# One unrolled program for a state-space, attention and mixture-of-experts layer, with constant waits and overlapping stages

### What is the reference?

```python
h = state_space(x, log_dt, B_ri, inv_A_real, A_imag, 512)          # (16, 256, 512)

def attn(x):                                                       # causal, rotary q and k
    q, k, v = x @ wq.T, x @ wk.T, x @ wv.T
    p = softmax(mask(rope(q) @ rope(k).T * scale))
    return (p @ v) @ wo.T

def ffn(x):
    topk_idx, topk_w = router(x, router_w, e_bias)                 # 3 of 8 groups, then 4 of 32 experts
    slots_token, slots_w = sort_into_slots(topk_idx, topk_w)       # 160 slots for each expert
    Xp = x[slots_token].reshape(E, C, d)
    Y = einsum('eci,eid->ecd', silu(Xp @ W_gate) * (Xp @ W_up), W_down)
    out = zeros((T, d)).at[slots_token].add(Y.reshape(E * C, d) * slots_w[:, None])
    return out + (silu(x @ shared_gate.T) * (x @ shared_up.T)) @ shared_down.T

h = h + attn(layernorm(h))
h = h + ffn(layernorm(h))
```

### Which lines change?

The four functions now return programs for each engine, and one block runs them behind each other; loops are unrolled in Python, so every wait is for a constant and the pace semaphores are gone. Tensors of different stages share SBUF and PSUM space. Each stage has heads that the stage ahead calls:

- the state space loads attention's constants and weights, splits three of them in its tail, and normalises and transposes the first 128 rows;
- the last batch of attention loads, normalises and transposes the first feed-forward block, computes its logits, splits weights, and starts the first gate and up products;
- the feed-forward stage loads the weights of the first four experts after its third block.

In attention the DMAs write into a double `stack` directly, without `raw` and the casts. The high part of the weights is rounded by GpSimd and no longer by ScalarE. In the experts the copies into `xtok` and `ytok` are gone: the indirect transfers take their indices from `tokens`.

```diff
@@ experts, GpSimd @@
-                pool.wait_ge(x_full, e.n - R + 1 + START)
-                pool.sem_inc(pace, 1)
-                g.tensor_copy(xtok[:, k], tokens[:, e.columns()]).then_inc(xpicked, 1)
-                pool.wait_ge(xpicked, e.n + 1 + START)
-                pool.sem_inc(pace, 1)
+            if e >= R:
+                pool.wait_ge(x_full, e - R + 1)
...
-                                         bass.IndirectOffsetOnAxis(xtok[:, k, h:h + 1].bitcast(U32), 0),
+                                     bass.IndirectOffsetOnAxis(tokens[:, 2 * e + h:2 * e + h + 1].bitcast(U32), 0),
...
+        pool.wait_ge(stage.ffn.out_stored, NBLK * 16)
+        for e in range(NE):
+            add(e)
+            if e and e + R - 1 < NE:
+                gather(e + R - 1)
@@ experts, SyncE @@
+    def sp_head(sp):
+        for e in range(R):
+            load(sp, e)
...
+        sp.wait_ge(stage.ffn.slots_out, stage.ffn.all_slots)
@@ attention, fill of q and k @@
-                        sp.dma_start(raw[part * DH:(part + 1) * DH, k, h], th[h * DH:(h + 1) * DH, k].bitcast(F32)
-                                     ).then_inc(stacked, 16)
+                    sp.dma_start(stack[t.other][part * DH:(part + 1) * DH, k, h].bitcast(F32),
+                                 th[h * DH:(h + 1) * DH, k].bitcast(F32)).then_inc(stacked, 16)
-            copy(stack[0:3 * DH, k, g], raw[0:3 * DH, k, :, g]).then_inc(done, 1)
@@ attention, weights: high part on GpSimd @@
+        def round_weights(k):
+            pool.wait_ge(w_loaded[k], 16)
+            g.tensor_copy(high(k).rearrange("p c d -> p (c d)"), staged(k)).then_inc(wh_ready, 1)
@@ state space, VectorE, last four steps @@
+            if n >= NSTEP - NSLOT:
+                attn.dve_first(dve, n - (NSTEP - NSLOT))
+    def dve_first(dve, step):
+        if step == 0:
+            statistics(dve, 0, [0])
+        elif step == 1:
+            normalise(dve, 0, [0])
+            lower_w(dve, 0)
+        elif step == 2:
+            lower_w(dve, 1)
+        else:
+            lower_x(dve, FIRST, 0)
+            lower_w(dve, 2)
@@ attention, last batch: the head of feed-forward @@
+                    if t.last:
+                        ffn.pe_head(pe, g, k)
+        ffn.pe_between(pe, 0)
+        weigh(NB * NG - 1, NG - 1, 1)
+        ffn.pe_between(pe, 1)
+    def pe_head(pe, g, k):
+        if (g, k) == (1, 1):
+            turn_x(pe, 0, (0, 1))
+        if (g, k) == (2, 1):
+            turn_x(pe, 0, (2, 3))
+        if (g, k) == (3, 1):
+            logits(pe, 0)
+    def pe_between(pe, k):
+        gate_or_up(pe, 0, 0, k)
+        if k:
+            scores(pe, 0)
+            for u in range(2):
+                pe.wait_ge(tp_free[u], 3)
@@ build @@
-    state_space(nc, c_in, params, h_dram)
-    attention(nc, h_dram, wqkvo, rope_tab, ident_in, identb_in, mask_in, h2_dram)
-    feed_forward(nc, h2_dram, rw_in, bias_in, ident_in, tri_in, ones_in, iota_in, shared_w, xn_dram, table, out)
-    experts(nc, gate_in, up_in, down_in, ident_in, xn_dram, table, out)
+        stages = (ssm, attn.programs, ffn.programs, moe.programs)
+        block = ctx.enter_context(nc.Block())
...
+            for stage in stages:
+                stage.pe(pe)
```

More of the change, by code:

```diff
@@ L2 @@
 import concourse.bass as bass
+from collections import namedtuple
 from concourse import mybir
@@ L23 @@
 LO, NHI = 128, 4
[L29 to L55, removed]
-    def did(self, ins):
-        ins.then_inc(self.sem, 1)
-        self.n += 1
[L61 to L74, removed]
@@ L934 @@
 DI = 256
+NI = DI // P
 ROUTE_SCALE = 2.5
[L936 removed]
+R = 4
+TQ = 4
+TB = TQ * P
+NBLK = T // TB
 FAR = 1 << 20
[L940 to L1460 removed]
@@ new lines, with __init__, did, wait @@
+Programs = namedtuple("Programs", "sp pool act dve pe")
+class Chain:
+    def __init__(self, sem):
+        self.sem, self.n = sem, 0
+    def did(self, ins):
+        ins.then_inc(self.sem, 1)
+        self.n += 1
+    def wait(self, eng):
+        eng.wait_ge(self.sem, self.n)
+    def step(self, eng, ins):
+        self.did(ins)
+        self.wait(eng)
+def share(nc, ctx, name, *plans):
+    out, most = [], 0
+    for plan in plans:
+        with ExitStack() as own:
+            out.append([own.enter_context(nc.sbuf_tensor(*tensor)) for tensor in plan])
+        size = sum(-(-int(np.prod(shape[1:])) * (2 if dt == BF16 else 4) // 32) * 32 for _, shape, dt in plan)
+        most = max(most, size)
+    ctx.enter_context(nc.sbuf_tensor(name, [P, most // 4], F32))
+    return out
@@ new lines, with state_space, wait_rows, sp_program @@
+class Stage:
+    pass
+def state_space(nc, sem, tensors, banks, c_in, params, h_dram, attn):
+    NSLOT = 4
+    JS = JG // NSLOT
+    SEED, HALFLO = 8, LO // 2
+    NSTEP = NCHUNK * NSLOT
+    prm, dt_, ear, tmp, seed, pw, hop, q, cin, w, wa, wb, tb, turned, kout = tensors
+    sa, sbt = wa[:].rearrange("p e j a c -> p (e j a c)"), wb[:].rearrange("p e j a c -> p (e j a c)")
+    ypow, ta, psk, scaled = banks
+    prm_in, exps, dchain, pchain = sem("prm_in"), sem("exps"), sem("ssm_dve"), sem("ssm_pool")
+    y_power, y_ready, hops_ready = sem("y_power"), sem("y_ready"), sem("hops_ready")
+    c_loaded = [sem(f"c_loaded{u}") for u in range(3)]
+    q_low, slot_scaled, q_ready, w_ready = sem("q_low"), sem("slot_scaled"), sem("q_ready"), sem("cw_ready")
+    k_ready, kout_ready = sem("k_ready"), sem("kout_ready")
+    h_written = [sem(f"h_written{u}") for u in range(2)]
+    js = lambda i: slice(i * JG, (i + 1) * JG)
+    def wait_rows(eng, chunks):
+        for u in range(2):
+            eng.wait_ge(h_written[u], chunks // 2 * 128)
+    def sp_program(sp):
+        sp.dma_start(prm[:, :, :], params[:, :, :]).then_inc(prm_in, 16)
+        def load(i):
+            if i >= 3:
+                sp.wait_ge(w_ready, i - 2)
+            sp.dma_start(cin[:, i % 3], c_in[:, i]).then_inc(c_loaded[i % 3], 16)
+        for i in range(3):
+            load(i)
+        attn.sp_constants(sp)
+        for i in range(NCHUNK):
+            if i == NCHUNK - 1:
+                wait_rows(sp, NCHUNK // 2)
+                attn.sp_first_rows(sp, 0)
+            sp.wait_ge(kout_ready, (i + 1) * NSLOT)
+            for h2 in range(2):
+                for a in range(NHI):
+                    p0 = h2 * 64 + a * NB
+                    dst = h_dram.rearrange("(c j e) d -> e c j d", c=NB, e=2)[
+                        h2, :, js(i), a * LO:(a + 1) * LO]
+                    sp.dma_start(dst, kout[p0:p0 + NB, i % 2, :, :]).then_inc(h_written[i % 2], 16)
+            if i + 3 < NCHUNK:
+                load(i + 3)
+        wait_rows(sp, NCHUNK)
+    def act_program(act):
+        A = nc.scalar.activation
+        act.wait_ge(prm_in, 16)
+        A(dt_[:, :], prm[:, 0, :], ACT.Exp).then_inc(exps, 1)
+        A(ear[:, :], prm[:, 1, :], ACT.Exp).then_inc(exps, 1)
+        for k in range(3):
+            act.wait_ge(y_power, k + 1)
+            A(ypow[:, k], pw[:, 3 + k], ACT.Copy).then_inc(y_ready, 1)
+        def scale(n):
+            i, s = divmod(n, NSLOT)
+            act.wait_ge(q_low, i + 1)
+            if n >= 2:
+                act.wait_ge(q_ready, n - 1)
+            for m in range(JS):
+                j = s * JS + m
+                src = q[:, i % 3, :, j, 0:HALFLO]
+                A(scaled[n % 2][:, m], src, ACT.Copy, scale=pw[:, 6, 0, i * JG + j:i * JG + j + 1])
+                last = A(turned[:, n % 2, m], src, ACT.Copy, scale=pw[:, 6, 1, i * JG + j:i * JG + j + 1])
+            last.then_inc(slot_scaled, 1)
+        def evict(n):
+            i, s = divmod(n, NSLOT)
+            if s == 0 and i >= 2:
+                act.wait_ge(h_written[i % 2], i // 2 * 128)
+            act.wait_ge(k_ready, n + 1)
+            A(kout[:, i % 2, s * JS:(s + 1) * JS, :], psk[n % 2][:], ACT.Copy).then_inc(kout_ready, 1)
+        for n in range(NSTEP):
+            scale(n)
+            if n == NSTEP - 1:
+                attn.act_first(act)
+            if n >= 2:
+                evict(n - 2)
+        evict(NSTEP - 2)
+        evict(NSTEP - 1)
+    def dve_program(dve):
+        v = nc.vector
+        ch = Chain(dchain)
+        TT = lambda o, a, b, op: ch.did(v.tensor_tensor(o, a, b, op))
+        t = [tmp[:, k, :] for k in range(8)]
+        ch.did(v.memset(ypow[:, 3, 0, 0:1], 1.0))
+        dve.wait_ge(prm_in, 16)
+        dve.wait_ge(exps, 2)
+        ch.did(v.scalar_tensor_tensor(t[0], ear[:, :], -0.5, dt_[:, :], ALU.mult, ALU.mult))
+        ch.did(v.scalar_tensor_tensor(t[1], prm[:, 2, :], 0.5, dt_[:, :], ALU.mult, ALU.mult))
+        ch.wait(dve)
+        ch.did(v.tensor_scalar(t[2], t[0], -1.0, 1.0, ALU.mult, ALU.add))
+        ch.did(v.tensor_scalar(t[3], t[0], 1.0, None, ALU.add))
+        TT(t[4], t[1], t[1], ALU.mult)
+        ch.wait(dve)
+        TT(t[5], t[2], t[2], ALU.mult)
+        TT(t[3], t[3], t[2], ALU.mult)
+        ch.wait(dve)
+        TT(t[5], t[5], t[4], ALU.add)
+        TT(t[3], t[3], t[4], ALU.subtract)
+        ch.wait(dve)
```

(291 more changed lines are left out.)

2322 lines of the change are left out of this document (939 added, 1383 removed).

### What does the profiler show before the change?

How to read it: one execution, slowest core, us unless ns; L and a number is a source line. 1 busy time by engine, 2 the same in 40 slices (tenths; PEclk the granted TensorE clock), 3 DMA queues, 4 the chain that set the end, 5 groups by cost and what they waited for, 6 DMA issues and landing times. The chain is left out here.

```text
span 1573.0 us, 28486 instructions
## 1 busy us (share of the span) xinstructions
PE 1314.6 (84%) x8578; PEld 1052.8 (67%) x8578; DVE 1043.9 (66%) x2717; ACT 739.8 (47%) x2063; POOL 620.4 (39%) x703
## 2 busy tenths in 40 slices
PE   0773699999999999999997499999999269999885
PEld 0662477777777777777775277777776267778764
DVE  8973588888888888888885477777776322333322
ACT  1994166666666666666666223233332023333332
POOL 2981212222222222221221055555556436666654
PEclk9996889999999999999998699999999679999998
DMA  0456333333344443443431513333331186668662
GB/s 29 84 113 210 94 88 99 106 99 102 110 120 120 120 120 107 120 120 107 108 103 57 185 53 105 107 107 107 107 107 54 31 281 199 216 187 249 205 177 34
DMA packets 96863, 190.56 MB, mean 121 GB/s; under 512 B 22015, under 2 KB 39231, under 8 KB 95920
## 3 DMA queue, kind: packets, MB, share of 16 engines
q1 hardware_dynamic: 69104, 142.69, 30.5%
q0 software_dynamic: 23584, 36.80, 9.0%
q10 hardware_dynamic: 4128, 10.49, 1.8%
HBM read 105.39 MB, written 44.75 MB: 95 GB/s over the span
## 5 line engine op out<-in xcount | busy, mean ns | idle before, releaser
L566 POOL DMA_DIRECT2D raw<-tl x128 | 67.2, 531 | 348.9 <-DVE tl L674 345.7
L794 PE MATMUL pj<-wh_qkvo,xh 128*128 128x512 f32 x384 | 162.9, 424 | 18.6 <-DVE tl L674 8.9
L1090 POOL DMA_INDIRECT slot_table<-tw,slots x144 | 144.9, 1007 | 51.8 <-issue 43.8
L794 PE MATMUL pj<-wh_qkvo,xl 128*128 128x512 f32 x384 | 154.1, 401 | 0.0
L794 PE MATMUL pj<-wl_qkvo,xh 128*128 128x512 f32 x384 | 153.8, 400 | 0.0
L1702 DVE COPY xTe<-px 128x320 f32<-128x320 f32 x64 | 28.4, 486 | 176.8 <-PE px L1611 176.8
L711 DVE TENSOR_SCALAR p<-p,rden 128x128 f32<-128x128 f32 (+1 forms) x512 | 135.5, 317 | 6.8
L595 ACT ACTIVATE p<-s,nbias 128x128 f32<-128x128 f32 x256 | 90.3, 368 | 75.1 <-DVE nbias L701 75.1
L336 PE MATMUL psk<-q,w 64*64 64x128 f32 x1024 | 65.4, 277 | 61.6 <-DVE q L289 58.9
L1578 POOL DMA_INDIRECT out_h<-y,ytok x64 | 94.1, 1471 | 40.6 <-POOL ytok L1574 28.7
L336 PEld LDWEIGHTS psk<-q,w 64*64 64x64 f32 x1024 | 58.0, 135 | 68.7 <-POOLq L320 46.9
(11 more groups left out here) (233 smaller groups left out, 3816.6 us busy)
## 6 DMA issues: line engine op xcount, KB each, us to landing
raw<-th SPq DMA_DIRECT2D x256, 128.0 KB, 3.4
raw<-tl POOLq DMA_DIRECT2D x128, 128.0 KB, 3.8
wg<-in_gate SPq DMA_DIRECT2D x32, 512.0 KB, 3.9
wu<-in_up SPq DMA_DIRECT2D x32, 512.0 KB, 4.9
wd<-in_down SPq DMA_DIRECT2D x32, 512.0 KB, 4.2
x<-h_dram POOLq DMA_DIRECT2D x17, 512.0 KB, 4.0
h_dram<-kout SPq DMA_DIRECT2D x64, 128.0 KB, 3.1
hres<-h_dram SPq DMA_DIRECT2D x16, 512.0 KB, 4.3
```

The source lines that it names most:

```text
L566: g.dma_start(raw[part * DH:(part + 1) * DH, k, h], tl[h * DH:(h + 1) * DH, k]).then_inc(low_stacked, 16)
L794: last = mm(dst, a, b, start=(m == 0), stop=(m == len(parts) - 1))
L1090: g.indirect_dma_start(table[:, :], bass.IndirectOffsetOnAxis(slots[:, q, k:k + 1].bitcast(U32), 0), tw[:, q, k, :], None, bounds_check=NE ...
```

### How long did it take before?

| stretch, us | stage | length | TensorE busy | VectorE busy | GpSimd busy | TensorE clock |
|---|---|---|---|---|---|---|
| 0 to 130 | state space | 130 | 65.37 | 101.39 | 82.52 | 1.00 |
| 130 to 200 | start of attention | 70 | 32.08 | 35.77 | 13.70 | 0.67 |
| 240 to 800 | attention | 560 | 534.67 | 467.48 | 134.32 | 1.00 |
| 840 to 905 | its last batch, start of feed-forward | 65 | 36.07 | 33.26 | 1.48 | 0.74 |
| 905 to 1220 | router and shared expert | 315 | 300.73 | 235.94 | 174.91 | 0.98 |
| 1245 to 1300 | start of the experts | 55 | 28.80 | 13.52 | 17.98 | 0.71 |
| 1300 to 1480 | experts | 180 | 165.73 | 61.77 | 118.39 | 0.98 |
| 1480 to 1573 | experts, end | 93 | 65.20 | 22.84 | 47.25 | 0.90 |

### Did it help?

Slower: a run takes 11.9% more time than it did.

The changed kernel takes 1762.01 us (median of four runs, 1761.11 to 1764.18) against 1574.76 us before: a ratio of 1.1193 with a 95% interval of 1.1138 to 1.1248. It is 12% slower. The profiled span is 1760.9 us with 24402 instructions and a mean granted clock of 0.899; before it was 1573.0 us at 0.947.

The account below looks back on a forecast made before the run. It took gaps between four serial stages to count in full, with TensorE setting the pace inside them. Gains of 33 + 10 + 28 + 5 + 6 + 25 + 12 = 119 us gave 1,459 us, range 1,420 to 1,495 us.

Parts of the forecast that it names:

- 25 us faster in pace: Experts: without GpSimd's index copies, 8.6 us an expert falls to TensorE's 7.7 us; 0.9 us for 28 experts is 25 us.
- 12 us shorter at the end: End of the experts: the adds that trail TensorE were to shrink by 12 us.
- The gap between the state space and the first scores of attention would shrink by 33 us: Into attention: 68 us from state space to first scores, in which TensorE works 32 us, were to become 35 us.
- The gap into the feed-forward stage would shrink by 28 us: From last output projection (869 us) to first gate matmul (900 us): head runs in last batch's gaps, 28 us go.
- 10 us inside attention: Attention: casts into the stack and the loop's pacing disappear; TensorE's waits total only 32 us, of which 10 us go.
- 5 us in the feed-forward loop: Feed-forward loop: waits for the count go, 5 us.
- 6 us on the way into the experts: Last shared to first expert matmul, 39 us: barrier and constant loads go, 6 us; last block's scatters stay.
- these waits were to stay: Attention: TensorE's waits for the divided probabilities, the largest part of its 32 us of waits there, were expected to remain.
- The way named for a slower kernel: Unrolled stream fetched anew: some 50 bodies stalling 3 us each, 150 us, ending near 1,610 us; slower had chance 0.03.

### Why was the prediction wrong?

The kernel was forecast 119 us faster, and it became 187 us slower. The main cause is the order of two calls on GpSimd in the expert stage. The change issues the scatter-add of expert e ahead of the gather for expert e+3; before, the gather came first. GpSimd takes its queue in order, so the gather waits until the down product of e is done and scaled, while TensorE needs the gathered rows one up product later. That closes a loop of 16.3 us: transposes, down product, scaling, add, gather, landing. With the gather put ahead of the add again and nothing else changed, the kernel took 1534.38 us in place of 1762.01 us, and is then 2.4% faster than the kernel before (ratio 0.9764, 0.9737 to 0.9791): 37 us, under a third of the forecast. With the two calls swapped in the kernel before alone, that one went from 1571.7 to 1818.36 us (one run). The Trainium skill, Perfetto Trace Analysis, section "Tensor Engine Instruction (MATMUL, LD_WEIGHTS)" under "Per-engine timelines", says that the execution queues of ScalarE, VectorE and GpSimd are strictly first-in, first-out. This trace agrees, with a gather of 2 us of issue standing behind an add that waited 12.93 us.

Point by point:

- **The experts would be 25 us faster in pace and 12 us shorter at the end.** This is the step that failed. It read GpSimd's waits for the index copies as the pace of the experts, priced their removal, and took it that everything left in the queue stayed in place. The stage took 216 us longer (517.27 against 301.27 us). What the forecast lacked is the number of gathers that run ahead: when the add of e is issued, the rows up to e+3 have been asked for before the change, and only those up to e+2 after it.
- **With the order mended, the same term was still too big.** The expert stage is then 10.9 us shorter than before (290.4 against 301.27 us), not 37: the pace gave 8.7 us (8.77 to 8.49 us an expert over 31), and the time from the last down product to the end 2.3 us (17.7 to 15.4 us), where 25 and 12 were forecast. GpSimd waits for one add to land before it issues the next (42.4 us over 16 adds in 180 us), and that takes the place of the copies. With the index copies put back and the gather still ahead of the add, the kernel took 1541.46 us, 7.1 us more and not 25.
- **The gap between the state space and the first scores of attention would shrink by 33 us.** The first scores came 2.2 us earlier. The head in the state space's tail makes VectorE wait 11.41 us for a load, ahead of products that the state space still needs, and the state space ended 19 us later. With the gather ahead of the add and this head moved behind the state space, the kernel took 1528.09 us, another 6.3 us less. The rest of the miss is that statistics, weight splits, 18 us of projections and 10.7 us of stacking still follow one another in the chain of that run's trace: even then the first scores came 60 us after the last state-space matmul (127.5 to 187.2 us), where the forecast had 35.
- **The gap into the feed-forward stage would shrink by 28 us.** From the output projection of batch 14 to the second gate and up product it is 75.67 us, before 76.18 us. The first block's head saves the pause behind attention and gives it back in attention's last batch, where VectorE waits 10.30 us for the block's load and normalises for 6.62 us, and TensorE stands 21.90 us. That is read from the trace; no run undid it alone.
- **Smaller gains of 10 us inside attention, 5 us in the feed-forward loop and 6 us on the way into the experts.** These came out at 9.6, 7.0 and 8.8 us. The sizes are near, but no run undid one of them alone, so that they came for the reasons named is not shown. One detail was off: TensorE waits for the divided probabilities ahead of two kinds of transposes, and these waits were to stay; for one kind (ptb) 10.3 of 10.6 us stayed, while the 8.8 us of the other (pta) went. That VectorE's casts, which are gone, caused the latter is a reading of the trace.
- **The way named for a slower kernel was not the one that came.** It was 3 us of stall for the fetching of each of some 50 unrolled bodies, ending near 1,610 us. The instruction queues moved 1.56 MB in place of 0.58 MB, but the same unrolled program took 1534.38 us with the gather ahead, so a cost of that size is ruled out; a smaller one is not.

TensorE's clock fell with the gaps. Between 1290 and 1700 us the granted share is 0.78, between 1300 and 1480 us of the kernel before it is 0.98; after idling 5 to 9 us for gathered rows, the transposes take 1.30 us in place of 0.72 us. This lies inside the 16.3 us and makes the loop longer: transposes and down product together take 6.4 us in the turn from 1442.89 us on, and 3.5 us in one with the gather ahead, so some 2.9 us of the loop are the lower clock (an estimate from one turn of each trace). But it follows the waits: with the gather ahead the same eight transposes take 0.74 us, and the run's mean clock is back at 0.952.

### What carries over to other kernels?

On an in-order queue, the place of an instruction is part of its cost: when work is reordered or put in ahead, ask of each wait in the queue what stands behind it and who needs that first. Issue prefetches ahead of the stores that wait for results, and count how many are in flight when the consumer asks; one fewer in a ring of four took the experts from 8.49 to 15.81 us each. Before a head is moved into the stage ahead, ask when its inputs land: here VectorE stood 11.41 and 10.30 us for two loads, in front of work that the running stage needed, and moving the first of the two heads back gained 6.3 us.

### What did the hardware show?

VectorE and GpSimd slowed each other where casts on GpSimd and arithmetic on VectorE both worked on SBUF tensors. One weight split of 128x2048 on VectorE took 2.28 us with GpSimd idle and 3.97 us beside GpSimd's casts in the changed kernel's tail of the state space. A cast of the same size on GpSimd took 1.89 us while VectorE waited, and 3.95 us beside that split. Normalising four tiles of 128x512 took 1.92 us before the change, and 6.62 us after it, beside 5.94 us of three casts on GpSimd. Two of these lines from the changed kernel, and one from the kernel before:

```profile
116.49 1.89 POOL L448 CAST wh_qkv<-stage_qkv 128x2048 fp32r<-128x2048 f32 x1
...
133.46 3.95 POOL L448 CAST woh<-stage_o 128x2048 fp32r<-128x2048 f32 x1
```

```profile
886.55 1.92 DVE L1306 TENSOR_SCALAR xn<-xn,mv,rstd 128x512 f32<-128x512 f32 x4 [1.24 <-POOL rstd L1100]
```

The rounding of weights was ScalarE's work before. The Trainium skill, SBUF — State Buffer, section "SBUF: two separate sides", says that the two engines share a port pair, which one holds for a whole instruction while another that needs it is blocked. The traces agree: 6.62 us is about the casts' 5.94 us and a little more, and the split that took 3.97 us began 1.8 us before the second cast ended, so that what is left is about the 2.28 us it takes alone. Nothing here tried the casts on ScalarE again, so what they cost the whole kernel is open.
